# Attention scores with 64 x 64 weights and four masked copies of the keys, rows ordered by sample

## What was changed

The weights of a score matmul become one sample's queries for 64 features (64 x 64, unmasked), and four masked copies of its keys stream (64 x 256). The two samples of a tile write the two halves of the output's partitions, so the rows of a score piece become (sample, query) and its columns (head, key). The order of the inner loops is swapped. A query eviction writes one copy instead of two; a key eviction writes four instead of two (ScalarE in four operations, VectorE in one); a value eviction is four operations instead of two. Masks are laid out by row, 64 keys wide, and features keep their natural order. All the steps' orders, their division between engines, the PSUM banks and the warm-up matmuls are drawn up anew. In the new lists VectorE evicts A.K1.0 and A.K0.1 and the queries A.Q1.0, A.Q0.0, A.Q0.1, A.Q1.1, B.Q1.0, B.Q0.1 and C.Q0.0, where before it evicted A.Q1.0 and A.Q0.0 alone; of the mask offsets (`off`) of A, GpSimd takes six and VectorE two, where before it was four each.

```diff
-WARM = {("A.zT", 0): 12, ("A.Q1", 0): 3, ("B.AO", 1): 3}
+WARM = {("A.zT", 0): 12, ("A.K0", 0): 3, ("A.oT", 1): 3, ("B.oT", 0): 2, ("B.oT", 1): 2, ("C.Q0", 1): 5}
...
-STORES = "1.0 0.0 1.1 0.1"
+STORES = "0.0 1.0 0.1 1.1"
...
-        q2 = per_unit("q2", [P, KC, UB, 2, S])
-        kAC, kB = per_unit("k2_AC", [P, KC, UB, 2, S]), per_unit("k2_B", [P, KC, UB, 2, S])
+        q2 = per_unit("q2", [P, KC, TOK])
+        kAC, kB = per_unit("k2_AC", [P, KC, 4, TOK]), per_unit("k2_B", [P, KC, 4, TOK])
...
-            return m.rearrange("p b k -> p (b k)").unsqueeze(1).broadcast_to([P, BL, TILE * S])
+            return m.unsqueeze(1).broadcast_to([P, NH // 2, S])
...
                 for c in range(KC):
-                    for b2 in range(TILE):
-                        for h in range(HALVES):
+                    for h in range(HALVES):
+                        for b2 in range(TILE):
                             rows_ = slice(h * S, (h + 1) * S)
-                            b = bs[h].rearrange("p (c s b k) -> p c s b k", c=KC, s=2, b=TILE)
-                            mm = nc.tensor.matmul(b[:, c, :, b2, :],
-                                                  q2[u][rows_, c, t * TILE + b2].rearrange("p e q -> p (e q)"),
-                                                  k2[a][u][rows_, c, t * TILE + b2], start=True, stop=True)
+                            dst = bs[h][b2 * S:(b2 + 1) * S, c * 4 * S:(c + 1) * 4 * S].rearrange("p (j k) -> p j k", j=4)
+                            mine = slice((t * TILE + b2) * S, (t * TILE + b2 + 1) * S)
+                            mm = nc.tensor.matmul(dst, q2[u][rows_, c, mine], k2[a][u][rows_, c, :, mine],
+                                                  start=True, stop=True)
...
-                for m in range(NPAIR):
-                    hp, n = divmod(m, BL)
-                    for e in range(2):
-                        last = nc.tensor.matmul(b[e * S:(e + 1) * S, m * w:(m + 1) * w],
-                                                prob[u][:, t * HALVES + hp, n, e * S:(e + 1) * S],
-                                                vz[a][u][:, t, e, m, :, :].rearrange("p b v -> p (b v)"),
-                                                start=True, stop=True)
+                for hp in range(HALVES):
+                    for n in range(BL):
+                        m = n // 2 * 4 + hp * 2 + n % 2
+                        for b2 in range(TILE):
+                            last = nc.tensor.matmul(b[b2 * S:(b2 + 1) * S, m * w:(m + 1) * w],
+                                                    prob[u][:, t * HALVES + hp, n, b2 * S:(b2 + 1) * S],
+                                                    vz[a][u][:, t, b2, m, :, :].rearrange("p e v -> p (e v)"),
+                                                    start=True, stop=True)
...
# ScalarE
-                q_all = b[:, 0:TOK].rearrange("p (b q) -> p b q", b=UB)
-                for e in range(2):
-                    if a == "C":
-                        last = nc.scalar.activation(q2[u][:, m, :, e, :], q_all, ACT.Copy, scale=qscale[:, e:e + 1])
...
+                q_all = b[:, 0:TOK]
+                if a == "C":
+                    last = nc.scalar.activation(q2[u][:, m, :], q_all, ACT.Copy, scale=SCALE)
...
-                for s in range(2):
+                for j in range(4):
                     if a == "C":
-                        last = nc.scalar.activation(k2[a][u][:, m, :, s, :], k_all, ACT.Copy, scale=parity[:, 2 + s:3 + s])
+                        last = nc.scalar.activation(k2[a][u][:, m, j, :], k_all, ACT.Copy, scale=quarter[:, j:j + 1])
...
                 for b2 in range(TILE):
-                    rows_ = slice(b2 * S, (b2 + 1) * S)
-                    dst = vz[a][u][rows_].rearrange("p t e m b v -> p (t e m) b v")[:, :, b2, 0:HD]
-                    nc.scalar.activation(dst, b[rows_].rearrange("p (n f) -> p n f", f=HD), ACT.Copy).then_inc(v_ready[a][u], 1)
+                    mine = b[b2 * S:(b2 + 1) * S].rearrange("p (t m e f) -> p t m e f", t=T, m=NPAIR, e=2)
+                    for e in range(2):
+                        last = nc.scalar.activation(vz[a][u][e * S:(e + 1) * S, :, b2, :, e, 0:HD], mine[:, :, :, e, :], ACT.Copy)
...
# VectorE
-                for s in range(2):
-                    if a == "C":
-                        last = nc.vector.tensor_scalar(k2[a][u][:, m, :, s, :], k_all, parity[:, 2 + s:3 + s], None, ALU.mult)
...
+                full = [P, 4, TOK]
+                k_all, mine = b[:, 0:TOK].unsqueeze(1).broadcast_to(full), quarter.unsqueeze(2).broadcast_to(full)
+                if a == "C":
+                    nc.vector.tensor_tensor(k2[a][u][:, m], k_all, mine, ALU.mult).then_inc(k_ready[a][m][u], 1)
+                else:
+                    c = BK[a] + m
+                    nc.vector.scalar_tensor_tensor(k2[a][u][:, m], k_all, bias[:, c:c + 1], mine, ALU.add,
+                                                   ALU.mult).then_inc(k_ready[a][m][u], 1)
```

More of the change, by code:

```diff
@@ new lines @@
+        A.T3.1 A.oT.0 A.T2.1 A.AO.0 A.O1.1 A.T1.1 C.K1.0 C.K0.0 A.O0.1 A.oT.1 B.zT.0 A.AO.1 B.Q0.0 B.Q1.0 C.cT.1
+        C.V.0 B.S1.0 B.zT.1 B.S0.0 C.K0.1 C.V.1 B.Q0.1 B.Q1.1 C.K1.1 B.T2.0 B.S1.1 B.T0.0 B.S0.1 B.T3.0 B.T1.0
+        B.O1.0 B.O0.0 B.oT.0 B.T1.1 B.AO.0 B.T0.1 B.T3.1 B.T2.1 B.O0.1 B.O1.1 B.oT.1 M.zT.0 B.AO.1 M.H0.0 M.H2.0
+        M.Y0.0 M.zT.1 M.H1.0 M.H3.0 M.Y1.0 M.H2.1 M.H3.1 M.H1.1 M.H0.1 M.Y2.0 M.Y0.1 M.Y3.0 M.Y1.1 C.xT.0 M.Y2.1
+        C.Q1.0 C.Q0.0 M.Y3.1 C.S1.0 C.S0.0 C.xT.1 C.Q0.1 C.Q1.1 C.T3.0 C.S0.1 C.T0.0 C.S1.1 C.T1.0 C.T2.0 C.O0.0
@@ L57 @@
+        B.K0.0 A.T1.1 C.K1.0 C.K0.0 A.oT.1 B.zT.0 W.C_o.0 B.Q0.0 C.cT.1 C.cThi.1 C.V.0 B.zT.1 C.K0.1 C.V.1 B.Q1.1
+        C.K1.1 B.T0.0 B.T2.0 B.T3.0 B.T1.0 B.oT.0 B.T1.1 B.T0.1 B.T3.1 B.T2.1 M.zT.0 M.H0.0 M.zT.1 M.H1.0 M.H2.0
+        M.H3.0 M.H0.1 M.H1.1 M.H2.1 M.H3.1 C.Q1.0 C.xT.1 C.Q0.1 C.Q1.1 C.T3.0 C.T0.0 C.T1.0 C.T2.0 C.T1.1 C.T0.1
+        C.oT0.0 C.T2.1 C.T3.1 C.oT0.1 C.oT1.0
     """,
     "dve": """
-        A.ln.0 A.off.0 small.0 A.norm.0 A.ln.1 A.Q1.0 A.norm.1 B.cTlo.0 A.Q0.0 W.B_kv0.0 C.ln.0 A.mask0.0 B.off.0
@@ L60 @@
[L60 to L69, removed]
+        A.ln.0 small.0 A.off.0 A.norm.0 A.ln.1 A.Q1.0 A.norm.1 A.K1.0 A.zT.1 A.Q0.0 W.B_kv1.0 C.ln.0 A.mask2.0
@@ new lines @@
+        A.mask3.0 B.off.0 A.K0.1 A.Q0.1 A.max2.0 A.sub2.0 A.mask1.0 A.mask0.0 A.max3.0 C.off.1 A.max1.0 A.Q1.1
+        B.off.1 A.max0.0 A.sub3.0 A.mask0.1 C.norm.0 A.off0.1 A.mask3.1 A.mask2.1 A.max0.1 A.sub0.1 A.max3.1
+        A.mask1.1 A.max2.1 A.O0.0 A.O1.0 A.off1.1 A.max1.1 W.C_k0.0 C.ln.1 A.AO.0 W.M_10.0 A.O1.1 B.ln.0 A.O0.1
+        C.off.0 B.norm.0 W.C_v0.0 W.M_11.0 C.norm.1 A.AO.1 B.ln.1 B.Q1.0 B.norm.1 B.mask2.0 B.mask3.0 B.mask0.0
+        B.off0.0 B.max2.0 B.max0.0 B.Q0.1 B.max3.0 B.mask1.0 B.off1.0 B.max1.0 B.mask3.1 B.mask1.1 B.off1.1
@@ new lines @@
+        B.mask0.1 B.max1.1 B.O1.0 B.O0.0 B.mask2.1 B.max3.1 B.max0.1 B.sub0.1 B.max2.1 B.sub2.1 B.AO.0 M.ln.0 B.O0.1
+        B.O1.1 M.norm.0 B.oT.1 M.zThi.0 M.zTlo.0 B.AO.1 M.ln.1 M.norm.1 M.zThi.1 M.Y3.0 C.xT.0 C.xTlo.0 C.Q0.0
+        M.Y3.1 C.mask3.0 C.max3.0 C.mask0.0 C.xTlo.1 C.max0.0 C.mask1.0 C.mask2.0 C.max1.0 C.max2.0 C.mask1.1
+        C.max1.1 C.mask0.1 C.max0.1 C.mask2.1 C.max2.1 C.O0.0 C.mask3.1 C.max3.1 C.sub3.1 C.oT0lo.0 C.O0.1 C.O1.0
+        C.AO0.0 C.oT0lo.1 C.O1.1 C.oT1lo.0 C.oT1.1 C.oT1lo.1 C.AO1.0 C.AO0.1 C.AO1.1
@@ L70 @@
     """,
     "pool": """
[L72 to L76, removed]
+        zero.A.0 zero.B.0 A.rstd.0 zero.A.1 zero.B.1 A.rstd.1 B.cTlo.0 W.B_kv0.0 B.cTlo.1 A.res.0 C.rstd.0 A.off2.0
@@ L77 @@
+        A.off3.0 A.res.1 A.off1.0 A.off0.0 A.sub1.0 A.sub0.0 A.off3.1 A.off2.1 A.sub3.1 A.sub2.1 W.C_q0.0 A.sub1.1
+        C.cTlo.0 B.res.0 C.rstd.1 B.rstd.0 W.C_o0.0 B.res.1 B.rstd.1 C.cTlo.1 B.off2.0 B.off3.0 B.sub2.0 B.sub0.0
+        B.sub3.0 B.sub1.0 B.off3.1 B.off0.1 B.sub1.1 B.off2.1 B.sub3.1 M.res.0 M.rstd.0 M.res.1 M.rstd.1 M.zTlo.1
+        C.sub3.0 C.sub0.0 C.sub1.0 C.sub2.0 C.sub1.1 C.sub0.1 C.sub2.1
     """,
@@ L81 @@
 HOMES = """
[L82 to L91, removed]
+    A.zT.0:0 A.K0.0:1 A.Q1.0:2 A.K1.0:3 A.Q0.0:4 A.zT.1:5 A.V.0:6 A.K1.1:7 A.S1.0:02 B.K1.0:1 A.Q0.1:3 A.K0.1:5
@@ new lines @@
+    B.K0.1:4 B.V.0:6 A.S0.0:02 B.K1.1:7 A.T2.0:1 A.Q1.1:5 A.V.1:3 B.K0.0:4 A.S0.1:20 A.T1.0:6 A.T3.0:1 A.S1.1:57
+    A.T0.0:3 C.cT.0:2 B.V.1:7 A.O0.0:6 A.T0.1:3 A.O1.0:5 A.T3.1:2 A.oT.0:1 A.T2.1:0 A.AO.0:3 A.O1.1:6 A.T1.1:5
+    C.K1.0:7 C.K0.0:1 A.O0.1:0 A.oT.1:2 B.zT.0:3 A.AO.1:4 B.Q0.0:5 B.Q1.0:6 C.cT.1:7 C.V.0:0 B.S1.0:12 B.zT.1:3
+    B.S0.0:45 C.K0.1:6 C.V.1:7 B.Q0.1:1 B.Q1.1:0 C.K1.1:2 B.T2.0:3 B.S1.1:46 B.T0.0:1 B.S0.1:70 B.T3.0:5
+    B.T1.0:2 B.O1.0:1 B.O0.0:6 B.oT.0:3 B.T1.1:0 B.AO.0:5 B.T0.1:7 B.T3.1:2 B.T2.1:1 B.O0.1:6 B.O1.1:4 B.oT.1:3
@@ L92 @@
+    M.zT.0:0 B.AO.1:7 M.H0.0:5 M.H2.0:2 M.Y0.0:16 M.zT.1:4 M.H1.0:3 M.H3.0:0 M.H2.1:7 M.H3.1:5 M.H1.1:4 M.H0.1:3
```

(150 more changed lines are left out.)

68 lines of the change are left out of this document (29 added, 39 removed).

## The computation

```python
# layer 0
x = x + attention(layernorm(x), layernorm(x), mask_A) @ w_ao      # A: self
x = x + attention(layernorm(x), ctx, mask_B) @ w_co               # B: cross
x = x + gelu(layernorm(x) @ w1 + b1) @ w2                         # M: MLP, 256 -> 1024 -> 256
# layer 1
x = x + tanh(gate) * attention(x, layernorm(ctx), mask_C) @ Wo    # C: cross
# attention: softmax((q @ k.T) / 4, masked) @ v for each head; A and B with biases on q, k, v
```

## The kernel as it stood

| | before |
|---|---|
| median of 3 runs | 131.16 us (130.5 to 131.45) |
| profiled execution, own time | 130.93 us |
| span of its slowest core | 128.6 us (cores 127.0 to 128.6) |
| mean granted TensorE clock | 0.983 on that core |
| busy: TensorE matmul, weight load | 119.4 us (93%), 103.5 us (81%) |
| busy: VectorE, ScalarE, GpSimd | 88.8 us (69%), 69.2 us (54%), 64.3 us (50%) |
| chain that ended last, by engine | PE 71%, DMA 9%, DVE 7% |

### Profiler output for the unedited kernel

The page is one execution under the profiler, slowest core; times in us unless marked ns, Lnnn a source line. Parts: engine busy times, 40 slices in busy tenths (PEclk is TensorE's granted clock), DMA queues, the critical chain, the costliest instruction groups (busy, mean ns, idle before and its releaser), DMA issues.

```text
span 128.6 us, 2998 instructions; the slowest of 8 cores (127.0 to 128.6 us)
## 1 busy us (share of the span) xinstructions
PE 119.4 (93%) x1154; PEld 103.5 (81%) x1154; DVE 88.8 (69%) x185; ACT 69.2 (54%) x136; POOL 64.3 (50%) x69
## 2 busy tenths in 40 slices
PE   5879999899999999999978889999999998898991
PEld 2258898698998889999966769999998987687981
DVE  0638799999999997998899837420024039898682
ACT  4036969887989869496464160460620222935510
POOL 7672595996994748699966336000000002973000
PEclk9999999888899999999999999999999999999999
DMA  3999896997100000000000000000000000000013
GB/s 75 179 307 299 148 280 188 284 320 289 38 0 0 5 0 0 3 5 0 5 0 0 0 0 5 0 0 5 0 0 0 0 0 3 5 0 0 5 41 122
DMA packets 4333, 8.40 MB, mean 65 GB/s; under 512 B 736, under 2 KB 1888, under 8 KB 4064
## 3 DMA queue, kind: packets, MB, share of 16 engines
q1 hardware_dynamic: 4176, 8.06, 22.1%
q10 hardware_dynamic: 144, 0.15, 0.3%
HBM read 7.69 MB, written 0.52 MB: 64 GB/s over the span
## 4 chain that ended last, share of the span: by engine, by line
PE 71%; DMA 9%; DVE 7%; SPq 4%; issue 3%; POOL 2%; ACT 1%; DVEq 0%
PE banks L437 18%; PE banks L467 11%; PE banks L453 10%; PE banks L506 9%; PE banks L493 9%; DMA maskB<-in_mask_Bx1xSxS_ff 9%; PE banks L483 9%; PE banks L407 3%; PE banks L519 2%; DVE prob L853 2%; DVE prob L840 2%; DVE rmax L849 1%; SPq L333 1%; POOL prob L1058 1%; SPq L343 1%
## 5 line engine op out<-in xcount | busy, mean ns | idle before, releaser
L1064 POOL TENSOR_TENSOR prob<-prob,rmax 128x512 f32<-128x512 f32 x19 | 21.0, 1117 | 31.0 <-DVE rmax L849 30.7
L650 ACT ACTIVATE prob<-banks 128x512 f32<-128x512 f32 x24 | 13.7, 598 | 9.5 <-PE banks L493 9.1
L849 DVE TENSOR_REDUCE rmax<-prob 128x8 f32<-128x512 f32 x24 | 15.9, 679 | 0.5 <-POOL prob L1058 0.2
L493 PE MATMUL banks<-consts,prob 128*128 128x128 f32 x96 | 14.3, 286 | 1.5 <-DVE prob L853 1.1
L467 PE MATMUL banks<-w_M,prob 128*128 128x256 f32 x64 | 15.0, 379 | 0.0
L493 PEld LDWEIGHTS banks<-consts,prob 128*128 128x128 f32 x96 | 10.9, 144 | 3.2 <-DVE prob L853 1.6
L881 DVE TENSOR_TENSOR tok_odd<-banks,x_and_bias 128x256 f32<-128x256 f32 x4 | 1.7, 425 | 16.1 <-PE banks L467 16.1
L467 PEld LDWEIGHTS banks<-w_M,prob 128*128 128x128 f32 x64 | 11.6, 190 | 1.3
L667 ACT ACTIVATE prob<-banks,consts 128x256 f32<-128x256 f32 x16 | 6.3, 477 | 11.4 <-PE banks L437 11.4
L1058 POOL TENSOR_TENSOR prob<-prob,maskB_off 128x512 f32<-128x512 f32 x7 | 9.3, 1349 | 1.7 <-DVE prob L840 1.6
L483 PE MATMUL banks<-k_AC,q 64*128 64x128 f32 x128 | 9.4, 291 | 0.4 <-issue 0.4
(11 more groups left out here) (153 smaller groups left out, 289.9 us busy)
## 6 DMA issues: line engine op xcount, KB each, us to landing
w_M<-in_w_M SPq DMA_DIRECT2D x2, 1024.0 KB, 17.5
ctx_feat<-in_ctx_features SPq DMA_DIRECT2D x2, 256.0 KB, 8.2
w_B_kv<-in_w_B_kv SPq DMA_DIRECT2D x1, 512.0 KB, 9.1
z_ctx<-in_ctx SPq DMA_DIRECT2D x2, 256.0 KB, 11.9
out<-tok_even SPq DMA_DIRECT2D x4, 128.0 KB, 1.8
brow<-in_rows SPq DMA_DIRECT2D x1, 384.0 KB, 11.3
...
```

The costliest lines, as they stand in the source:

```text
L493: last = nc.tensor.transpose(b[:, n * P:(n + 1) * P], prob[u][:, r, n, :], ident[:, :])
L650: nc.scalar.activation(prob[u][:, r, :, :].rearrange("p n k -> p (n k)"), b, ACT.Exp).then_inc(exped[u][r], 1)
L849: nc.vector.tensor_reduce(rmax[u][:, r, :], by_row(u, r), AX.X, ALU.max).then_inc(piece_step[u][r], 1)
L1064: nc.gpsimd.tensor_tensor(p3, p3, rmax[u][:, r, :].unsqueeze(2).broadcast_to([P, BL * TILE, S]), ALU.subtract).then_inc(piece_step[u][r], 1)
```

## Forecast, written ahead of the run

TensorE was taken to set the pace (busy 26.24 of 27.00 us from 25 to 52 us). Gains of 0.5 us in each of two attentions and 1 us in scores and order, less 1 us, gave 130.1 us, range 127.0 to 135.5.

## On the chip

Change in run time: +3.6%.

The changed kernel took 135.59 us (median of 6 runs, 135.42 to 135.93), the kernel before 130.89 us beside it (130.49 to 131.45): 1.0363 times as long, with a 95% interval of 1.0313 to 1.0412. Its profiled execution took 135.42 us, with spans of 131.6 to 133.6 us.

The account below looks back on a forecast made before the run.

Parts of the forecast that it names:

- Four quarter-array matmuls overlap as two halves did, so the scores keep their time: In the score matmuls: two scores stay at 1.99 us, or fall a little with the smaller weight loads.
- The feared other side: In the score matmuls: only two quarters overlap, two scores take 3.98 us, six pairs add 12 us; 139 us.
- A query loses one operation, a key gains two on ScalarE or takes 1.3 us on VectorE, values cost 0.6 us more: In the evictions: query pieces save 6 us, key and value pieces cost over 10 us; ScalarE operations of 562 to 567 ns.
- The first attention loses 1 us by this: In the first attention: the costlier key and value evictions come early, beside context work, and lose 1 us.
- Half a microsecond is gained in each of the last two attentions, by the lighter query evictions: In the last two attentions: query savings fall later, on the path, and gain about 0.5 us in each.
- 1 us is gained in scores and order: In the scores and the order of steps: a gain of 1 us.
- Nine more warm-ups lie in gaps: On TensorE: nine more warm-up matmuls add busy time, mostly in gaps.

## Looking back

### Why the prediction was wrong

The forecast was 130.1 us, and the kernel took 135.59 us against 130.89 us. The main cause is the new lists of steps (their order and their division between engines), not the new scores. The old arithmetic put into the new lists took 133.2 us against 127.5 us on cores at the full clock, 5.7 us more. The changed kernel with its key evictions made cheap (one ScalarE operation of 1.2 us in place of four that take 1.9 us together, three of the four masks left out) stayed at 131.65 us, while the same cheap evictions in the old lists took 126.45 us: with the new arithmetic the new lists cost 5.2 us. The new arithmetic with its full evictions costs 4.1 us in the old lists, where ScalarE holds it; the two losses do not add up, as the new lists take that load off ScalarE and lose as much by waits of their own. Moving three steps of its last attention, so that x is transposed ahead of a score and its low part made ahead of a maximum, took it from 131.3 us (without its late warm-ups) to 130.1 us. That accounts for 1.2 of some 4 us.

The rest is argued from lists and traces; no run took it away. The old lists put another TensorE step between the last product with the values and the transposed output that needs it (a transpose of the context, a key projection, a transpose for the MLP), and between the transposed x and the second unit's query (a score). The new lists put nothing but warm-ups there, and without these TensorE idled 1.37, 1.27 and 0.87 us ahead of the three transposed outputs and 1.46 us ahead of the query. Only the last of these four waits was taken away by a run. In the first attention the chain, at clocks near 1.00, has no TensorE piece between 36 and 46 us: it runs through VectorE's and GpSimd's steps up to the layer norm ahead of the second attention, so filling the idle time there would not have been enough. About 1.9 us of that piece are VectorE and GpSimd holding each other up (last section). At a clock of 0.83 the chain stays on TensorE there, and the new lists are 7.4 us slower with the old arithmetic all the same. With the one-operation key copies, on core 0 of either run, they lose 5.6 us at that clock: 2.7 us in the first attention, 1.1 us in the second and 1.4 us in the last. What costs the 2.7 us there stays open.

Step by step:

- *Four quarter-array matmuls overlap as two halves did, so the scores keep their time.* They do: 16 records of 256 columns take 1.02 us, 64 ns a record, where a record of 256 columns over the whole array takes 1.73 us / 8 = 216 ns. In the trace four records start within 20 ns, and the next four 216 ns after them. The Trainium skill, "TensorEngine Tiling (Array Packing)", section "Tiling Modes", has four independent tiles of 64 x 64, and the trace agrees, at 3.4 times. The feared other side (two quarters at once, 139 us) did not come.
- *A query loses one operation, a key gains two on ScalarE or takes 1.3 us on VectorE, values cost 0.6 us more.* The durations held: 474 ns for the one query operation, four of 563 ns for a key of the first two attentions (overlapping, 1.93 to 1.96 us, where two took 1.02 us), 1.28 us on VectorE. The values cost four of 387 ns, 1.55 us against 1.22 us, so 0.3 us.
- *The first attention loses 1 us by this.* Mis-sized: in the changed kernel it lost 2.4 us on one core, and 4.0 us on another whose clock there equals that of before. In the lists of the kernel before, the new arithmetic begins the scores of the second attention 5.1 us later and loses 4.1 us in all, with ScalarE busy 25.26 of 27 us. With the key copies in one operation the same kernel took 126.45 us, below the 127.5 us of before. ScalarE had 22.56 of 27 us filled before the change, and a stretch that full has no room for 0.9 us more with each key piece.
- *Half a microsecond is gained in each of the last two attentions, by the lighter query evictions.* This failed in the new lists: the second attention lost 1.0 us and the last 0.9 us, in the waits above. In the old lists the new arithmetic did gain 0.6 us in the last attention.
- *1 us is gained in scores and order.* This is the step that failed most. The scores gained about 0.5 us over twelve of them, and a slightly shorter time is what the arithmetic brings when ScalarE does not hold it (with one-operation key copies, three masks left out, and the old lists 126.45 us on two cores against 127.45 us at the full clock, 140.55 against 141.25 us at 0.83). No row stood behind a gain by the order; the new lists lost 5.2 us with these key copies and 5.7 us with the old arithmetic. They do relieve ScalarE, by two key pieces and five more query pieces on VectorE and, in the first attention, two more offsets on GpSimd, and then TensorE waits for VectorE and GpSimd, as the chain at clocks near 1.00 shows.
- *Nine more warm-ups lie in gaps.* They do: without the late twelve, the kernel took 131.3 us, and the gap ahead of the query was 1.46 us of idle time. They fill waits, and do not make them. At 0.83, too, the place ahead of the first attention's transposed output was idle for 0.83 us without them, and took 0.89 us with them in the run with one-operation key copies.
